# A transformer layer on graphs: work reordered around the second attention's end, and the hi part of late h blocks written by ScalarE

## The chip, the cores and the metric

The kernel runs on the 8 cores of one Trainium2 chip. Each core gets 16 of the 128 graphs, all weights, and writes its own part of the output; the cores don't talk to each other. The metric is the device time of one execution in microseconds, that of the slowest core. Engines: TensorE (PE), VectorE (DVE), ScalarE (ACT), GpSimd (POOL), and SyncE (SP), which issues the loads.

## What is computed

One pre-norm transformer layer on 128 graphs of 64 nodes with 512 features, 8 heads of 64, a hidden size of 2048, and attention masked by each graph's adjacency:

```python
nx = _layernorm(x, ln1_g, ln1_b)
q, k, v = nx @ Wq + bq, nx @ Wk + bk, nx @ Wv + bv         # split into 8 heads
scores = where(adj, q k^T / sqrt(64), -1e9)                # per graph and head
out = softmax(scores) v
x = x + out @ Wo + bo
nx = _layernorm(x, ln2_g, ln2_b)
return x + gelu(nx @ W1 + b1) @ W2 + b2
```

All of it is float32. x is (128, 64, 512).

## The kernel before

**Products.** A float32 operand is split into a hi part (rounded to the type fp32r) and a lo part (the rest, `raw - hi`), and a product is three matmuls: hi x lo, hi x hi, lo x hi (`three`, L1135 to L1137). So each operand needs a hi copy (on ACT for weights and transposed rows, L593, L615, L681, L689; on DVE for h, L944) and a subtraction for the lo part (POOL for weights, L470 and L512; DVE for the rest, L884, L922, L946, L965).

**Tiles and stages.** A core's 1024 tokens are two tiles of 512, each four blocks of 128 (two graphs). Blocks are numbered 0 to 7. The norms are numbered 0 to 7 for the first and 8 to 15 for the second, so norm 12 is that of block 4. First come norm, Q, K and V of tile 0, then tile 1's beside the attention of blocks 0 to 3 (the first attention), then the second attention (blocks 4 to 7) beside the first tile's W1 product (`first_hidden_pair`, `hidden_half`), then both tiles' MLP. That MLP uses sums of quarters of W1 and of the normed rows, so that fewer products do: `sums` and `left_lo` on POOL with `left_hi` on ACT make the weight parts (groups `left` 0 to 7), `right_sum`, `right_lo` on DVE and `right_hi` on ACT the row parts (T2, T3, T4, T1, B22); PE's `p6`, `p7`, `p4`, `p5`, `p3` are products of six matmuls, whose results DVE adds up (`u2`, `u3`, `c21`, `c22`, `c12`) to blocks of the hidden layer, c = 0 to 7.

**h and down.** There are 32 h blocks of 128 x 512, r = 0 to 31: 16 chunks of the hidden layer for each tile. For each, ACT makes the gelu (`gelu`, L666 and L673), DVE the hi copy and the lo part (`cut_h`, L944 and L946) into two alternating buffers, and PE adds its product with W2 into four PSUM banks (`down`, twelve matmuls). The hi copy of block r must wait until `down(r - 2)` has read the buffer (`mlp_done`, `acc_done`). The first eight `gelu` are of the first tile, directly from `stash`; from the ninth on they come behind `c21`, `c22` or `c12`. `LEAD` is the number of `down` steps ahead of the loop of `p6`, `p7` and `p4` that is written out for PE at L1446.

**Order.** Every engine runs one instruction list, written out by hand, in order; between engines there are only waits on counters. The lists around the change are: on POOL the calls from `norm_power(SUBS + 3)` to `sums(1)` (L546 to L563), with `norm_power(m)` giving 1/sqrt of norm m's variance (L464); on ACT the loop of the second attention and the gelus behind it (L773 to L844); on DVE the loop over n from `apply_mask` to `mean_and_variance` (L1065 to L1073) and the `cut_h`, `right_sum`, `right_lo` and `c21` calls behind it; on PE `first_hidden_pair` (L1271) and the loops at L1444 to L1450. In the attention, PE does `scores`, DVE mask, shift and division (`apply_mask`, `shift`, `divide`), ACT the exponential, PE the transposes (`transpose_probs`) and the product with v (`attend`), ACT and DVE split the result (`out_o`, `lo_o`), PE multiplies by Wo (`project_out`), and DVE adds the residual (`residual`, L931), from which norm 8 and on are made (`row_stats`, `mean_and_variance`, `normalise`).

**Banks.** `ps_unit` has two PSUM banks, used in turn in the order of `STREAM`; a step waits until its bank's last content is out (`await_bank`). So `hidden_half(7, 0)` waits for `residual(6)`.

## Time and profile before

| what | us |
|---|---|
| median of 3 runs | 312.49 |
| their range | 312.43 to 332.18 |
| profiled execution, its own time | 311.96 |
| its span on the slowest core (6 of 0 to 7) | 310.4 |
| PE busy in the span | 291.0 (94%) |
| DVE busy | 197.8 (64%) |
| ACT busy | 128.7 (41%) |
| POOL busy | 158.8 (51%) |

Spans of the eight cores lie between 307.7 and 310.4 us. All times inside the kernel count from the span's start. In the rows L12 is line 12 of the kernel. Matmuls are pipelined and their ends are modelled, so a busy PE isn't PE at its peak; the distance from start to start is the better measure. Idle time of an engine that bounds nothing costs nothing.

### The profile page before, as it was taken

How to read it: one execution, taken by the hardware profiler on the slowest of the kernel's cores; microseconds unless marked ns; L12 is line 12 of the kernel's file. 1: busy time of each engine (PE TensorE's matmuls, PEld its weight loads, DVE VectorE, ACT ScalarE, POOL GpSimd, SP SyncE). 2: the span in 40 equal slices, each digit the busy share in tenths (PEclk: the TensorE clock that was granted, in tenths of full speed). 3: DMA queues.
4: the chain of work that ended last, by engine and by line, in shares of the span. 5: the costliest groups of instructions: out<-in, count | busy, mean ns of one | idle time of the engine just before them, and what ended most of it. 6: DMA issues, size and time to landing. Idle time of an engine off the chain costs nothing.

```text
span 310.4 us, 5304 instructions; the slowest of 8 cores (307.7 to 310.4 us)
## 1 busy us (share of the span) xinstructions
PE 291.0 (94%) x1741; PEld 234.6 (76%) x1741; DVE 197.8 (64%) x295; ACT 128.7 (41%) x250; POOL 158.8 (51%) x128
## 2 busy tenths in 40 slices
PE   5799999999999899699895899999999999999995
PEld 5688887777887677478774677888888878888884
DVE  2748613567664647474699996579857887444443
ACT  2477379233466565257856504223223331111100
POOL 1526954960070019556348799858829998000000
PEclk9699999999999999899999599999999999999999
DMA  6999000003030000340694000304174030000003
GB/s 173 314 249 239 29 2 1 0 8 132 2 120 20 0 2 2 101 135 3 173 207 164 0 0 2 103 0 136 34 217 145 26 123 1 0 3 0 0 0 137
DMA packets 16299, 23.31 MB, mean 75 GB/s; under 512 B 1416, under 2 KB 8720, under 8 KB 16272
## 3 DMA queue, kind: packets, MB, share of 16 engines
q1 hardware_dynamic: 16256, 22.96, 25.4%
q8 instruction: 15, 0.25, 0.3%
q14 instruction: 12, 0.10, 0.1%
q10 hardware_dynamic: 16, 0.00, 0.0%
HBM read 20.86 MB, written 2.10 MB: 74 GB/s over the span
## 4 chain that ended last, share of the span: by engine, by line
PE 74%; DVE 8%; issue 7%; ACT 6%; POOL 3%; DMA 1%; DVEq 0%; ACTq 0%; POOLq 0%
PE ps_unit L1135 11%; PE ps_unit L1137 10%; PE ps_unit L1136 10%; PE ps_unit L1194 4%; PE ps_pair L1135 4%; PE ps_o L1135 4%; PE ps_o L1136 4%; PE ps_o L1137 4%; PE ps_pair L1137 4%; PE ps_pair L1136 4%; ACT zT_full L606 2%; PE ps_pT L1137 2%; PE ps_pT L1135 2%; PE ps_pT L1136 2%; DVE h_hi L944 2%
## 5 line engine op out<-in xcount | busy, mean ns | idle before, releaser
L470 POOL TENSOR_TENSOR w_lo<-w_raw,w_hi 128x512 fp32r<-128x512 f32 x24 | 33.0, 1391 | 31.8 <-ACT w_hi L593 31.8
L489 POOL TENSOR_TENSOR left_raw<-left_raw,left_raw 128x512 f32<-128x512 f32 x24 | 35.3, 1479 | 1.7
L512 POOL TENSOR_TENSOR left_part<-left_raw,left_part 128x512 fp32r<-128x512 f32 x20 | 30.0, 1523 | 11.4 <-ACT left_part L681 11.4
L464 POOL TENSOR_TENSOR rstd<-var_eps,neg_half 128x1 f32<-128x1 f32 x16 | 9.5, 598 | 41.1 <-DVE var_eps L862 40.9
L946 DVE TENSOR_TENSOR h_lo<-h,h_hi 128x512 fp32r<-128x512 f32 x24 | 28.3, 1179 | 2.5
L673 ACT ACTIVATE h<-h,cols_sb 128x512 f32<-128x512 f32 x16 | 11.5, 719 | 38.4 <-DVE h L980 36.1
L944 DVE CAST h_hi<-h 128x512 fp32r<-128x512 f32 x24 | 16.8, 701 | 13.6 <-PE ps_o L1137 11.3
L1135 PE MATMUL ps_o<-w_lo,h_hi 128*128 128x512 f32 x64 | 25.4, 397 | 0.0
L1136 PE MATMUL ps_o<-w_hi,h_hi 128*128 128x512 f32 x64 | 25.4, 397 | 0.0
L1137 PE MATMUL ps_o<-w_hi,h_lo 128*128 128x512 f32 x64 | 25.3, 395 | 0.0
L681 ACT ACTIVATE left_part<-left_raw 128x512 fp32r<-128x512 f32 x20 | 11.6, 622 | 22.7 <-POOL left_raw L489 22.7
L673 ACT ACTIVATE snap<-snap,cols_sb 128x512 f32<-128x512 f32 x8 | 5.8, 721 | 32.1 <-DVE snap L988 32.1
L1135 PE MATMUL ps_pair<-w_lo,h_hi 128*128 128x512 f32 x32 | 13.1, 411 | 6.1 <-DVE h_lo L946 6.0
L1135 PE MATMUL ps_unit<-wo_lo,oT_hi 128*128 128x512 f32 x32 | 13.1, 410 | 2.8 <-DVE oT_lo L922 2.7
L884 DVE TENSOR_TENSOR zT_lo<-zT_full,zT_hi 128x512 fp32r<-128x512 f32 x8 | 5.5, 692 | 15.7 <-ACT zT_hi L615 15.7
L869 DVE TENSOR_SCALAR z<-rows,moments,rstd 128x512 f32<-128x512 f32 x12 | 11.1, 922 | 6.5 <-POOL rstd L464 6.5
L931 DVE TENSOR_TENSOR rows<-ps_unit,rows 128x512 f32<-128x512 f32 x8 | 5.5, 691 | 14.8 <-PE ps_unit L1137 14.8
L855 DVE BATCH_NORM_STATS2 stats<-rows 128x6 f32<-128x512 f32 x16 | 11.1, 692 | 6.1 <-DMA rows<-x 5.2
L606 ACT ACTIVATE yT_full<-ps_zT,cols_sb 128x128 f32<-128x128 f32 x32 | 12.0, 460 | 6.2 <-PE ps_zT L1207 6.2
L1136 PEld LDWEIGHTS ps_o<-w_hi,h_hi 128*128 128x128 f32 x64 | 12.3, 192 | 2.7
L1137 PEld LDWEIGHTS ps_o<-w_hi,h_lo 128*128 128x128 f32 x64 | 12.3, 192 | 2.7
L1135 PEld LDWEIGHTS ps_o<-w_lo,h_hi 128*128 128x128 f32 x64 | 12.3, 192 | 2.6
(185 smaller groups left out, 839.7 us busy)
## 6 DMA issues: line engine op xcount, KB each, us to landing
left_raw<-W SPq DMA_DIRECT2D x28, 256.0 KB, 4.0
w_raw<-W SPq DMA_DIRECT2D x16, 256.0 KB, 6.4
rows<-x SPq DMA_DIRECT2D x8, 256.0 KB, 7.3
w_raw<-W SPq DMA_DIRECT2D x2, 1024.0 KB, 5.5
out<-rows SPq DMA_DIRECT2D x8, 256.0 KB, 2.2
wv_raw<-Wv SPq DMA_DIRECT2D x4, 256.0 KB, 5.4
wq_raw<-Wq SPq DMA_DIRECT2D x4, 256.0 KB, 7.4
wk_raw<-Wk SPq DMA_DIRECT2D x4, 256.0 KB, 7.7
```

Source lines behind the costliest of these rows:

```text
L470: pool.tensor_tensor(lo, raw, hi.bitcast(FP32), ALU.subtract).then_inc(w_ready_pool, 1)
L489: pool.tensor_tensor(out[:, :, :], a[:, :, :], b[:, :, :], sign).then_inc(left_sums, 1)
L512: pool.tensor_tensor(lo[:, :, :], raw[:, :, :], hi[:, :, :].bitcast(FP32), ALU.subtract)\
L606: act.activation(full[:, c, :], turned(m)[:, c, :], ACT.Identity, bias=beta_col[:, c:c + 1], scale=g_col[:, c:c + 1]).then_inc(zT_full_rea ...
L673: ins = act.activation(h_rows(r), h_rows(r), ACT.Gelu, bias=b1_col[:, c:c + 1])
L681: act.activation(hi[:, :, :], raw[:, :, :], ACT.Copy).then_inc(left_hi_ready, 1)
L944: dve.tensor_copy(h_hi[:, q % 2, :], h_rows(q)).then_inc(h_hi_ready, 1)
L946: dve.tensor_tensor(h_lo[:, q % 2, :], h_rows(q), h_hi[:, q % 2, :].bitcast(FP32), ALU.subtract)\
L1135: pe.matmul(ps, lhs_hi, rhs_lo, start=start, stop=False, skip_group_check=adds_on)
L1136: pe.matmul(ps, lhs_hi, rhs_hi, start=False, stop=False, skip_group_check=adds_on)
L1137: return pe.matmul(ps, lhs_lo, rhs_hi, start=False, stop=stop, skip_group_check=adds_on)
L1194: ins = pe.matmul(ps_unit[t % 2][:, :], (zT_hi, zT_lo)[lhs][0][:, c, own], wv[rhs][:, c, :], start=k == 0, stop=k == len(products) - 1)
```

## The change

**PE.** In `first_hidden_pair` the chunks take turns: two passes of chunk 0, two of chunk 1, then the last pass of each, and each chunk waits for its bank only ahead of its own first pass. `LEAD` grows from 6 to 7. The loop over c begins with `p6`, `p7` of c = 0 and 1, then `p4(0)`, `down(7)`, `p4(1)`; from c = 2 on it runs as before.

**POOL.** The power of norm 12 moves between the cuts of W1's second quarter, that of norm 13 behind `sums(0)`; the cuts of W2 chunks 4 and 5 move ahead of the power of norm 15. Ahead of `sums(1)` stands a new wait, for four `right_ready`, that is until T2 and T3 are split.

**ACT.** The cuts (hi copies) of W2 chunks 2 to 7 move: 2 and 3 behind `left_hi(0)`, 4 and 5 between `out_o(7)` and `stash(6)`, 6 and 7 behind `gelu(2)`. From the ninth block on ACT also writes the hi part behind the gelu (`gelu_and_hi`), with the waits that DVE had, and `left_hi(2)` moves behind the tenth block.

**DVE.** In the second attention `lo_o(n)` stands ahead of `normalise`, and the first `right_sum` (norm 12's columns) between `divide(7)` and `residual(6)`. `cut_h(7)` stands ahead of the loop over c, `cut_h(8)` behind `c21(0)`. From the ninth block on `cut_h` is only the lo part, which waits for ACT.

```diff
--- before.py
+++ after.py
@@ -56,7 +56,7 @@
 PAIRS = FC // 2
-LEAD = PAIRS - 2
+LEAD = PAIRS - 1
 def w2_chunk(r):
@@ -293,6 +293,7 @@
         b2_added = sem("b2_added")
         h_ready = sem("h_ready")
         h_hi_ready = sem("h_hi_ready")
+        late_h_hi_ready = sem("late_h_hi_ready")
         h_parts_ready = sem("h_parts_ready")
         mlp_done = sem("mlp_done")
         acc_done = sem("acc_done")
@@ -546,20 +547,22 @@
             norm_power(SUBS + 3)
             for k in range(KC):
                 cut_lo(W1_CHUNK + KC + k)
+                if k == 1:
+                    norm_power(SUBS + SL)
                 if k < SL - 1:
                     add_bv(SL + 1 + k)
-            norm_power(SUBS + SL)
             cut_lo(W2_CHUNK)
             cut_lo(W2_CHUNK + 1)
+            sums(0)
             norm_power(SUBS + SL + 1)
-            sums(0)
             left_lo(0)
             norm_power(SUBS + SL + 2)
-            cut_lo(W2_CHUNK + 2)
-            cut_lo(W2_CHUNK + 3)
+            for c in range(2, 6):
+                cut_lo(W2_CHUNK + c)
             norm_power(SUBS + SL + 3)
-            for c in range(4, 8):
-                cut_lo(W2_CHUNK + c)
+            cut_lo(W2_CHUNK + 6)
+            cut_lo(W2_CHUNK + 7)
+            pool.wait_ge(right_ready, KC)
             sums(1)
             left_lo(1)
             cut_lo(W2_CHUNK + 8)
@@ -672,6 +675,17 @@
                     c = w2_chunk(r)
                     ins = act.activation(h_rows(r), h_rows(r), ACT.Gelu, bias=b1_col[:, c:c + 1])
                 ins.then_inc(h_ready, 1)
+            def gelu_and_hi(r):
+                gelu(r)
+                i, k = (r - 2) // FC, (r - 2) % FC
+                if k == FC - 1:
+                    act.wait_ge(acc_done, SL * (i + 1))
+                else:
+                    act.wait_ge(mlp_done, (FC - 1) * i + k + 1)
+                act.wait_ge(h_ready, r + 1)
+                act.activation(h_hi[:, r % 2, :], h_rows(r), ACT.Copy).then_inc(late_h_hi_ready, 1)
             def left_hi(j):
@@ -783,28 +797,29 @@
                 out_o(n)
                 if t < SL - 1:
                     exps(n + 1)
+                else:
+                    cut_hi(W2_CHUNK + 4)
+                    cut_hi(W2_CHUNK + 5)
                 stash(2 * t)
                 if t == 1:
                     cut_hi(W2_CHUNK)
                     cut_hi(W2_CHUNK + 1)
                 if t == SL - 1:
-                    cut_hi(W2_CHUNK + 2)
-                    cut_hi(W2_CHUNK + 3)
                     gelu(0)
                 stash(2 * t + 1)
                 if t == SL - 2:
                     left_hi(0)
+                    cut_hi(W2_CHUNK + 2)
+                    cut_hi(W2_CHUNK + 3)
             gelu(1)
             full_zT(SUBS + SL + 2)
             gelu(2)
-            cut_hi(W2_CHUNK + 4)
-            cut_hi(W2_CHUNK + 5)
+            cut_hi(W2_CHUNK + 6)
+            cut_hi(W2_CHUNK + 7)
             gelu(3)
             full_zT(SUBS + SL + 3)
             gelu(4)
-            cut_hi(W2_CHUNK + 6)
-            cut_hi(W2_CHUNK + 7)
             right_hi("T2")
             gelu(5)
             right_hi("T3")
@@ -815,33 +830,33 @@
             cut_hi(W2_CHUNK + 8)
             cut_hi(W2_CHUNK + 9)
-            left_hi(2)
-            gelu(8)
+            gelu_and_hi(8)
             cut_hi(W2_CHUNK + 10)
             cut_hi(W2_CHUNK + 11)
-            gelu(9)
+            gelu_and_hi(9)
+            left_hi(2)
             right_hi("T1")
             cut_hi(W2_CHUNK + 12)
-            gelu(10)
+            gelu_and_hi(10)
             right_hi("B22")
             cut_hi(W2_CHUNK + 13)
-            gelu(11)
+            gelu_and_hi(11)
             left_hi(3)
-            gelu(12)
+            gelu_and_hi(12)
             cut_hi(W2_CHUNK + 14)
             cut_hi(W2_CHUNK + 15)
-            gelu(13)
-            gelu(14)
+            gelu_and_hi(13)
+            gelu_and_hi(14)
             left_hi(4)
-            gelu(15)
+            gelu_and_hi(15)
             left_hi(5)
-            gelu(16)
+            gelu_and_hi(16)
             left_hi(6)
-            gelu(17)
-            gelu(18)
+            gelu_and_hi(17)
+            gelu_and_hi(18)
             left_hi(7)
             for q in range(19, TILES * FC):
-                gelu(q)
+                gelu_and_hi(q)
         @block.vector
@@ -935,14 +950,13 @@
                 dve.wait_ge(h_ready, q + 1)
                 if q == 0:
                     dve.wait_ge(pv_done, SL)
-                if q >= 2:
-                    i, c = (q - 2) // FC, (q - 2) % FC
-                    if c == FC - 1:
-                        dve.wait_ge(acc_done, SL * (i + 1))
-                    else:
-                        dve.wait_ge(mlp_done, (FC - 1) * i + c + 1)
-                dve.tensor_copy(h_hi[:, q % 2, :], h_rows(q)).then_inc(h_hi_ready, 1)
-                dve.wait_ge(h_hi_ready, q + 1)
+                if q < PAIRS:
+                    if q >= 2:
+                        dve.wait_ge(mlp_done, q - 1)
+                    dve.tensor_copy(h_hi[:, q % 2, :], h_rows(q)).then_inc(h_hi_ready, 1)
+                    dve.wait_ge(h_hi_ready, q + 1)
+                else:
+                    dve.wait_ge(late_h_hi_ready, q - PAIRS + 1)
                 dve.tensor_tensor(h_lo[:, q % 2, :], h_rows(q), h_hi[:, q % 2, :].bitcast(FP32), ALU.subtract)\
                    .then_inc(h_parts_ready, 1)
@@ -1065,15 +1079,16 @@
             for n in range(SL, SUBS - 1):
                 apply_mask(n + 1)
                 shift(n + 1)
+                lo_o(n)
                 if n > SL:
                     normalise(SUBS + n - 1)
-                lo_o(n)
                 divide(n + 1)
+                if n == SUBS - 2:
+                    right_sum(SUBS + SL)
                 residual(n)
                 row_stats(SUBS + n)
                 mean_and_variance(SUBS + n)
             normalise(2 * SUBS - 2)
-            right_sum(SUBS + SL)
             lo_o(SUBS - 1)
             right_sum(SUBS + SL + 1)
             cut_h(0)
@@ -1095,13 +1110,18 @@
             cut_h(6)
             right_lo("T4", 0)
             right_lo("T4", 1)
-            for c in range(PAIRS):
-                if c:
-                    c21(c - 1)
+            cut_h(7)
+            for c in range(2):
                 u2(c)
                 u3(c)
-                cut_h(LEAD + 1 + c)
+            c21(0)
+            cut_h(8)
+            for c in range(2, PAIRS):
+                c21(c - 1)
+                u2(c)
+                u3(c)
+                cut_h(LEAD + c)
                 if c in (3, 4):
                     right_lo("T1", c - 3)
                 if c in (5, 6):
@@ -1270,12 +1290,12 @@
             def first_hidden_pair():
-                for q in range(2):
-                    await_bank(("hidden", q))
-                for lhs, rhs in ((0, 0), (1, 0), (0, 1)):
-                    if lhs == 0:
-                        pe.wait_ge((zT_hi_ready, zT_ready)[rhs], SUBS + SL)
-                    for q in range(2):
+                for q, passes in ((0, ((0, 0), (1, 0))), (1, ((0, 0), (1, 0))), (0, ((0, 1),)), (1, ((0, 1),))):
+                    for lhs, rhs in passes:
+                        if lhs == 0 and rhs == 0:
+                            await_bank(("hidden", q))
+                        if q == 0 and lhs == 0:
+                            pe.wait_ge((zT_hi_ready, zT_ready)[rhs], SUBS + SL)
                         for k in range(KC // 2):
                             if q == 0 and lhs == 1:
                                 await_weight(pe, W1_CHUNK + k)
@@ -1443,10 +1463,16 @@
             turn(SUBS + SL + 3)
             for r in range(2, LEAD):
                 down(r)
-            for c in range(PAIRS):
+            for c in range(2):
                 p6(c)
                 p7(c)
-                down(LEAD + c)
+            p4(0)
+            down(LEAD)
+            p4(1)
+            for c in range(2, PAIRS):
+                p6(c)
+                p7(c)
+                down(LEAD - 1 + c)
                 p4(c)
             for c in range(2):
                 p5(c)
```

## Rows read from the trace of the kernel before

**Rows 1.** The page's chain that ended last: share of the span by engine.

```profile
PE 74%; DVE 8%; issue 7%; ACT 6%; POOL 3%; DMA 1%; DVEq 0%; ACTq 0%; POOLq 0%
```

**Rows 2.** Busy time by stretch: PE, PEld, DVE, ACT, POOL (instructions), clock, DMA.

```profile
130.00:190.00 60.00, 53.03 (x310) 41.74 (x309) 46.87 (x67) 32.23 (x65) 38.24 (x29) 0.92 0.31 88
190.00:307.00 117.00, 116.74 (x515) 96.11 (x513) 75.27 (x96) 27.36 (x44) 59.47 (x41) 1.00 0.18 55
```

**Rows 3.** Timeline, PE's resumptions: start, length, work, in brackets idle before, releaser.

```profile
107.11 1.17 PE L1284 MATMUL ps_unit<-yT_hi,w_hi 128*128 128x512 f32 x4 [1.14 <-ACT v L623]
...
128.24 0.47 PE L1135 MATMUL ps_unit<-wo_lo,oT_hi 128*128 128x512 f32 x1 [2.75 <-DVE oT_lo L922]
...
154.87 0.47 PE L1135 MATMUL ps_pair<-w_lo,h_hi 128*128 128x512 f32 x1 [0.92 <-DVE h_lo L946]
...
171.99 0.77 PE L1135 MATMUL ps_pair<-w_lo,h_hi 128*128 128x512 f32 x1 [4.64 <-DVE h_lo L946]
...
186.63 0.47 PE L1135 MATMUL ps_unit<-T_lo,left_part 128*128 128x512 f32 x1 [1.10 <-DVE h L976]
...
251.07 0.47 PE L1135 MATMUL ps_pair<-w_lo,h_hi 128*128 128x512 f32 x1 [0.26 <-DVE h_lo L946]
```

**Rows 4.** Timeline of PE, steps of the hidden pair, attention, down and p6.

```profile
109.96 0.60 PE L1231 MATMUL ps_pT<-ident,probs 128*128 128x128 f32 x4
...
132.63 0.62 PE L1231 MATMUL ps_pT<-ident,probs 128*128 128x128 f32 x4
...
190.81 0.39 PE L1135 MATMUL ps_pair<-w_lo,h_hi 128*128 128x512 f32 x1
...
194.89 0.39 PE L1135 MATMUL ps_unit<-T_lo,left_part 128*128 128x512 f32 x1
...
303.55 0.39 PE L1135 MATMUL ps_pair<-w_lo,h_hi 128*128 128x512 f32 x1
```

**Rows 5.** Timeline of ACT: yT_hi, v, oT_hi of block 5, first gelu.

```profile
104.96 0.63 ACT L615 ACTIVATE yT_hi<-yT_full 128x512 fp32r<-128x512 f32 x1
...
106.07 0.60 ACT L623 ACTIVATE v<-ps_unit 128x512 f32<-128x512 f32 x1
...
122.67 0.66 ACT L645 ACTIVATE oT_hi<-ps_o 128x256 fp32r<-128x256 f32 x2
...
152.56 0.63 ACT L666 ACTIVATE h<-h 128x512 f32<-128x512 f32 x1
```

**Rows 6.** Timeline of POOL: a power, left_lo(0), two cuts, sums(1).

```profile
125.26 0.54 POOL L464 TENSOR_TENSOR rstd<-var_eps,neg_half 128x1 f32<-128x1 f32 x1
...
142.33 3.78 POOL L512 TENSOR_TENSOR left_part<-left_raw,left_part 128x512 fp32r<-128x512 f32 x3 [2.21 <-ACT left_part L681]
...
164.19 2.76 POOL L470 TENSOR_TENSOR w_lo<-w_raw,w_hi 128x512 fp32r<-128x512 f32 x2 [3.90 <-ACT w_hi L593]
...
166.92 4.27 POOL L489 TENSOR_TENSOR left_raw<-left_raw,left_raw 128x512 f32<-128x512 f32 x3
```

**Rows 7.** Timeline of DVE: statistics, lo_o, residual, right_sum alone and beside POOL.

```profile
119.75 0.15 DVE L862 TENSOR_SCALAR var_eps<-moments 128x1 f32<-128x1 f32 x1
...
127.23 0.74 DVE L922 TENSOR_TENSOR oT_lo<-ps_o,oT_hi 128x256 fp32r<-128x256 f32 x2
...
143.78 0.69 DVE L931 TENSOR_TENSOR rows<-ps_unit,rows 128x512 f32<-128x512 f32 x1 [2.46 <-PE ps_unit L1137]
...
145.66 0.15 DVE L862 TENSOR_SCALAR var_eps<-moments 128x1 f32<-128x1 f32 x1
...
161.29 0.42 DVE L954 TENSOR_TENSOR yT_full<-yT_full 128x256 f32<-128x256 f32 x1
...
164.29 1.51 DVE L955 TENSOR_TENSOR yT_full<-yT_full 128x256 f32<-128x256 f32 x1
```

**Rows 8.** Timeline of DVE: the last block's hi and lo parts.

```profile
301.78 0.43 DVE L944 CAST h_hi<-snap 128x512 fp32r<-128x512 f32 x1 [1.50 <-PE ps_o L1137]
...
302.31 0.69 DVE L946 TENSOR_TENSOR h_lo<-snap,h_hi 128x512 fp32r<-128x512 f32 x1
```

## The prediction

> **What bounds the kernel now.** I read four views. The page's chain of waits says that TensorE (PE) carries 74% of the chain that ends last, VectorE (DVE) 8%, ScalarE (ACT) 6% and GpSimd (POOL) 3% [rows 1]. The busy times by stretch then show two regimes: from 190 to 307 us PE is busy 116.74 of 117, so that only its number of matmuls counts there; from 130 to 190 it is busy 53.03 of 60 at a mean clock of 0.92, with DVE busy 46.87 [rows 2]. So I looked for PE's holes. In the timeline the resumption after each has an idle time and its releaser: 1.14 us at 107.11 (a copy of ACT), 2.75 at 128.24 (DVE's `oT_lo`), 0.92 at 154.87 and 4.64 at 171.99 (DVE's `h_lo`), 1.10 at 186.63 (DVE's `u3`), and 0.26 at 251.07 [rows 3]. Last, PE's pace: a `down` of twelve matmuls and a product of six take 194.89 - 190.81 = 4.08 us, 0.227 each, so a `down` takes 2.72 [rows 4]. After the hole of 2.75 the twelve of `project_out(5)` took 132.63 - 128.24 = 4.39 [rows 3, 4]: in this stretch the clock was for a time granted at its lower level (1.2 of 2.4 GHz), as the mean of 0.92 shows [rows 2]. A hole of 2.75 thus cost 1.67 more, while around the holes of 1.1 I take none, since their neighbours keep the pace. "Shift" below is the time of an instruction after the change less its time now.
>
> **First hidden pair: shift -1.0.** PE now waits for both banks before its first matmul: the copy of `v` ends at 106.07 + 0.60 = 106.67, and PE goes on 0.44 later [rows 3, 5]. After the change chunk 0 waits for its own, earlier bank and for `yT_hi`, whose copy ends at 104.96 + 0.63 = 105.59 [rows 5]; with the same 0.44 its four matmuls start at 106.03 and lie in the hole. Eight remain from 107.11: 8 x 0.227 + 0.08 of restart puts the next transposes at 109.0, not 109.96 [rows 4]. ACT's snapshots behind it move along. If nothing else followed, this alone would be 0 to 1.2.
>
> **`lo_o` before `normalise`, the power earlier on POOL: shift -5.3.** The hole of 2.75 is DVE's queue: `oT_hi` is there at 122.67 + 0.66, but `lo_o(5)` stands behind `normalise(12)`, which waits for POOL's power at 125.26; that waits behind weights and `add_bv`, though its variance was there at 119.75 + 0.15 [rows 5, 6, 7]; so `lo_o(5)` comes only at 127.23. With `lo_o` first, `oT_lo` is ready near 122.8 (times less 1.0), and `project_out(5)` needs it at 124.4. So the hole goes, 2.75 + 0.16 (a matmul's modelled 0.39 overlaps the next by that), and the slow clock's 1.67: 4.5. The next in the way is the softmax: `normalise(12)` now lies between `lo_o` and `divide(6)`, beside POOL's continuous work. I work out `probs` for 127.3, where PE would be at 127.05. 1.0 + 4.5 - 0.25 = 5.3. The power moved past two `add_bv` and two cuts costs these 0.55, with `attend(7)` some 15 us away.
>
> **What POOL does to DVE.** Beside an idle POOL a 128x256 sum of `right_sum` takes 0.42; in the five POOL instructions from 164.19 to 171.2 each takes 1.51 [rows 6, 7]: one DVE operation gets through per POOL operation. A residual that reads PSUM keeps its 0.69 even beside `left_lo` [rows 6, 7]. The Trainium skill, in "SBUF — State Buffer" (section "SBUF: two separate sides"), says that a DVE operation with two SBUF inputs and a GpSimd one exclude each other for whole instructions; by that rule each such sum could take one whole POOL operation and its own time, 1.26 + 0.42 = 1.68, so seven collisions would cost 1.2 more than by the row, and the change would end at 303.4, inside my forecast.
>
> **`right_sum(12)` before `residual(6)`: +1.2.** This speaks against the change. `sums(0)` moves ahead of the power of block 13 on POOL, which comes near 134.0; `normalise(13)` and `divide(7)` follow until 136.6, in time for PE's transposes at 138.1. Then four sums stand before `residual(6)`, and POOL's three `left_lo(0)` (3.78 in all [rows 6]) run from 137.0. If two sums get through before, the other two end at 140.6, the residual at 141.35, and `hidden_half(7,0)`, which needs the residual's bank at 140.4, starts at 141.6: 1.2 late. If three get through it is 0, if one, 2.45. I take the middle. Shift -4.1.
>
> **The way to `down(0)`: +1.2.** Now PE waits 0.92 there, for the table load and `gelu(0)` (ready at 153.19 [rows 5]). After, gelu is early: the cuts of two weights leave its front. But DVE is late. From 141.35: statistics to the variance 1.3 [rows 7] = 142.7; the power 0.8 with the handover = 143.5; `normalise(14)` behind a cut of POOL, 145.2; `lo_o(7)` 0.74 [rows 7] = 146.0; four `right_sum(13)` beside POOL's cuts of W2+3 to 5, 4.45 = 150.45; `cut_h(0)` 0.43 + 0.1 + 0.69 [rows 8] = 151.7; PE 0.25 later, 151.95 against 154.87. Shift -2.9; PE, due at 153.8 - 4.1 = 149.7, waits 2.2. If right_sum(13) meets no POOL work, 2.8 of this goes; if the wait lowers the clock as that of 2.75 did, 1.6 is added. `cut_h(1)` behind `residual(7)` and `cut_h(2)` behind `normalise(15)` lose 0.2 more: `down(2)` at 158.9, shift -2.7.
>
> **`down(4)` and its 4.64: shift -7.3.** The hole of 4.64 is `right_sum(15)` and `cut_h(4)` beside POOL's cuts and `sums(1)` [rows 3, 6, 7]. One `right_sum` is now done earlier, the cuts of W2+6 and 7 end near 157.5, and POOL then waits for four `right_ready`, so that DVE runs alone: `right_sum(14)` 1.6, `cut_h(3)` 1.2, `right_sum(15)` 1.6, `cut_h(4)` 1.2, with 0.35 of handover from 158.65 to 164.45. `down(4)` starts at 164.7, where PE is due at 164.55; now it is 171.99.
>
> **From there to the end: shift -10.3.** From 171.99 to `p6(2)` at 194.89 PE needs 22.90 [rows 3, 4], of which seven groups of twelve matmuls (four `down`, six half-size products) are 7 x 2.72 = 19.04. The other 3.86 are the slow clock and the 1.10 before `p4(0)`. After the change `p6(1)` and `p7(1)` cover `u3(0)`, and the 2.2 us hole is earlier; POOL, released by `right_lo("T3")`, meets `cut_h(6)`, which I price at 0.75, and 0.1 for a restart. 164.7 + 19.04 + 0.85 = 184.6, against 194.89: -10.3.
>
> **The hi part on ACT: 0.** 24 casts leave DVE; each costs ACT 0.63 (the copy to `yT_hi`, same shape [rows 5]) for 0.43 [rows 8]. PE is full there [rows 2]. A hi part waits for the `down` two before; then 0.1 + 0.63 + 0.13 + 0.69 + 0.25 = 1.8, while PE has at least one `down`, 2.72. Up to the sixteenth block that wait is over before gelu's input is there. What queues behind it on ACT is the next gelu and `left_hi`; POOL waits for those, with over 3 us to spare on the S1 and S4 parts, 0.9 to 1.5 on `left_lo(3)`. At the end, `h_hi` starts at 301.78 and `down(31)` at 303.55 [rows 4, 8]: 301.78 + 0.63 + 0.13 + 0.69 + 0.25 = 303.48, just in time (bounds 0 to +0.3). The 0.26 at 251.07 is the only gain, 0 to 0.4. The Trainium skill, in "VectorE: DVE Perf Modes" (section "The TRN2 errata — SBUF-src ops pay a fixed extra latency per instruction"), prices 512 elements at (224 + 512) / 1.2 GHz = 0.61 on ACT; the row's 0.63 decides. DMA: no transfer is added, and each is issued by the same event, earlier by the shift.
>
> **Sum.** -1.0 - 4.3 + 1.2 + 1.2 + 0.2 - 4.6 - 3.0 = -10.3. The profiled execution took 311.96, which gives 301.7; the median of the three is 312.49, so I predict 302.2.
>
> **Rivals.**
> A, the pile-up is worse: one sum before `left_lo` (+1.25), the clock falls after `down(0)`'s wait (+1.6), half a us elsewhere: -7, or 305.5. For it: DVE is busy 46.87 of 60 [rows 2]. Chance 0.13.
> B, no pile-up: `residual(6)` in time (-1.2), `right_sum(13)` free of POOL (-1.5): -13, or 299.5. For it: phases of 0.3 us decide. Chance 0.13.
> C, POOL becomes the bound: held until `right_ready`, it has `left_lo(3)` some 1 us before `p6(6)`, near 211; 2 us late gives 304.2. Against it: from 130 to 307 it is busy 38.24 + 59.47 of 177 [rows 2]. Chance 0.08.
> D, slower: the hi part's handover from PE to ACT to DVE. A pair of `down` leaves 5.4 us for a chain of 1.8; from 5.9 on, each of 24 blocks would lose 0.5, 12 us in all: 314. ACT is busy 27.36 of 117 there [rows 2], so nothing speaks for it but that ACT's queue is in order. Chance 0.03.
> E, the order only moves the waits: each hole filled on PE comes back as a DVE wait, -3 to -6: 308. Against it: POOL's gate. Chance 0.06.
> My forecast (-8.5 to -12) has the remaining 0.57.
>
> **How the numbers follow.** A measurement of this kernel tells about 2%, 6.2 us, from no change: the border is 306.2. Forecast, B, C and most of A are beyond it: 0.88; E and the rest 0.09; D 0.03. The range goes from B with `cut_h(6)` free (298.5) to A with one us more (306.5).
>
> **What would show it.** Right: PE at 109.0, 127.3 and about 164.7 for the transposes of blocks 4 and 6 and for `down(4)`; no hole above 1 us but near 141 and 150; clock 1.00 after 130. Wrong: a mean clock below 0.97 from 130 to 190, `h_lo` waiting for ACT behind 190, or `p6(6)` released by POOL's `left_part`.

## The result and the profile after

The changed kernel takes 300.44 us (median of 4, 299.98 to 300.91) against 312.43: a ratio of 0.9626 [0.9595, 0.9656], 12.0 us less, for a forecast of 302.2. All medians and ratios from here on leave out executions that were disturbed, with one half of the chip at a lower clock. The profiled execution took 299.98 (before: 311.96), its slowest core is again core 6, with a span of 298.3 (before: 310.4); all rows below are of core 6 unless another is named.

The page after: busy times, and the chain that ended last.

```profile
PE 286.0 (96%) x1741; PEld 231.3 (78%) x1741; DVE 176.7 (59%) x271; ACT 142.5 (48%) x274; POOL 157.2 (53%) x128
...
PE 80%; DVE 5%; issue 5%; ACT 4%; DMA 3%; POOL 2%; SPq 0%; DVEq 0%; ACTq 0%; POOLq 0%
```

PE's share of the chain rose from 74% to 80% [rows 1]. DVE's busy time fell by 21 us (197.8 to 176.7), ACT's rose by 14. Busy time by stretch, after, in the columns of [rows 2]:

```profile
130.00:190.00 60.00, 55.67 (x306) 44.61 (x305) 46.99 (x68) 34.20 (x67) 37.36 (x29) 1.00 0.35 101
190.00:296.00 106.00, 104.88 (x463) 86.52 (x461) 52.39 (x66) 36.89 (x60) 57.45 (x41) 1.00 0.18 57
138.00:150.00 12.00, 9.33 (x71) 7.15 (x70) 10.68 (x14) 8.06 (x16) 8.62 (x7) 1.00 0.25 79
```

The clock is whole (0.92 before [rows 2]), and PE idles 4.3 us from 130 to 190 instead of 7. DVE is as busy there as it was (46.99 against 46.87), although the stretch now holds more of the program. PE's timeline after, at the steps that the prediction named:

```profile
105.23 0.70 PE L1304 MATMUL ps_unit<-yT_hi,w_hi 128*128 128x512 f32 x2
...
108.12 0.60 PE L1251 MATMUL ps_pT<-ident,probs 128*128 128x128 f32 x4
...
126.25 0.60 PE L1251 MATMUL ps_pT<-ident,probs 128*128 128x128 f32 x4
...
142.07 0.47 PE L1155 MATMUL ps_unit<-yT_lo,w_hi 128*128 128x512 f32 x1 [2.67 <-DVE rows L946]
...
151.71 0.47 PE L1155 MATMUL ps_pair<-w_lo,h_hi 128*128 128x512 f32 x1 [1.28 <-DVE h_lo L960]
...
158.50 0.47 PE L1155 MATMUL ps_pair<-w_lo,h_hi 128*128 128x512 f32 x1 [0.21 <-DVE h_lo L960]
...
164.04 0.39 PE L1155 MATMUL ps_pair<-w_lo,h_hi 128*128 128x512 f32 x1
...
183.20 0.39 PE L1155 MATMUL ps_unit<-T_lo,left_part 128*128 128x512 f32 x1
...
294.49 0.39 PE L1157 MATMUL ps_o<-w_hi,h_lo 128*128 128x512 f32 x1
```

Of the holes before [rows 3] those of 1.14, 2.75, 4.64, 1.10 and 0.26 are gone; 1.28 stand at `down(0)` instead of 0.92, and 2.67 at `hidden_half(7,0)` are new, both of DVE's making. Behind 158.50 none is over 0.2. Before 54 us, where nothing was changed, this execution is already 0.6 ahead of the one before (a step at 54.01 then starts at 53.41 now), so 0.6 of each shift below isn't the change's:

| step | predicted shift | measured | less 0.6 |
|---|---|---|---|
| transposes(4) | -1.0 | 108.12 - 109.96 = -1.84 | -1.2 |
| transposes(6) | -5.3 | 126.25 - 132.63 = -6.38 | -5.8 |
| down(0) | -2.9 | 151.71 - 154.87 = -3.16 | -2.6 |
| down(2) | -2.7 | 158.50 - 161.62 = -3.12 | -2.5 |
| down(4) | -7.3 | 164.04 - 171.99 = -7.95 | -7.3 |
| p6(2) | -10.3 | 183.20 - 194.89 = -11.69 | -11.1 |
| last matmul | -10.3 | 294.49 - 306.72 = -12.23 | -11.6 |

(161.62 and 306.72 are the starts of `down(2)` and of the last matmul in the trace of before.)

Now the two holes. DVE after, from `divide(7)` to `residual(6)`, and the sums of blocks 6 and 7 later:

```profile
135.83 0.69 DVE L931 TENSOR_TENSOR probs<-probs,rowrec 128x512 f32<-128x512 f32 x1
136.44 1.52 DVE L968 TENSOR_TENSOR yT_full<-yT_full 128x256 f32<-128x256 f32 x1
137.88 1.51 DVE L969 TENSOR_TENSOR yT_full<-yT_full 128x256 f32<-128x256 f32 x1
139.31 1.48 DVE L971 TENSOR_TENSOR t_raw<-yT_full 128x256 f32<-128x256 f32 x1
140.90 0.43 DVE L973 TENSOR_TENSOR yT_full<-yT_full,t_raw 128x256 f32<-128x256 f32 x1
141.24 0.68 DVE L946 TENSOR_TENSOR rows<-ps_unit,rows 128x512 f32<-128x512 f32 x1
...
158.16 0.42 DVE L968 TENSOR_TENSOR yT_full<-yT_full 128x256 f32<-128x256 f32 x1
...
161.17 0.42 DVE L969 TENSOR_TENSOR yT_full<-yT_full 128x256 f32<-128x256 f32 x1
```

POOL after, in the same time, with the new wait on `right_ready`:

```profile
135.88 4.64 POOL L513 TENSOR_TENSOR left_part<-left_raw,left_part 128x512 fp32r<-128x512 f32 x3 [1.70 <-ACT left_part L695]
...
143.93 5.59 POOL L471 TENSOR_TENSOR w_lo<-w_raw,w_hi 128x512 fp32r<-128x512 f32 x4
...
167.33 4.69 POOL L490 TENSOR_TENSOR left_raw<-left_raw,left_raw 128x512 f32<-128x512 f32 x3 [10.17 <-DVE T_lo L979]
```

Three sums of `right_sum(12)` pair off with the three `left_lo(0)`, 1.5 us each, the fourth runs alone in 0.43, and `residual(6)`, for which PE waits, stands behind them. Beside the waiting POOL (10.17 us) every sum takes 0.42: this is what filled the hole of 4.64. The Trainium skill, in "SBUF — State Buffer" (section "SBUF: two separate sides"), has the second of two such operations blocked for the whole of the first; by that rule a sum would take an estimated 1.26 + 0.42 = 1.68. The rows say 1.48 to 1.52, and the rows decide.

### The profile page after: what moved, and what is told of

Same layout as the page of the kernel before. It is cut to its first block, busy times and chain, and to the rows that moved or that the text cites. A ratio compares the mean times of both kernels' runs of the same rounds, so it can differ in the third digit from the quotient of the medians.

```text
span 298.3 us, 5329 instructions; the slowest of 8 cores (293.1 to 298.3 us)
## 1 busy us (share of the span) xinstructions
PE 286.0 (96%) x1741; PEld 231.3 (78%) x1741; DVE 176.7 (59%) x271; ACT 142.5 (48%) x274; POOL 157.2 (53%) x128
## 4 chain that ended last, share of the span: by engine, by line
PE 80%; DVE 5%; issue 5%; ACT 4%; DMA 3%; POOL 2%; SPq 0%; DVEq 0%; ACTq 0%; POOLq 0%
PE ps_unit L1155 12%; PE ps_unit L1157 11%; PE ps_unit L1156 11%; PE ps_o L1157 5%; PE ps_o L1155 5%; PE ps_o L1156 5%; PE ps_pair L1155 5%; PE ps_pair L1157 4%; PE ps_pair L1156 4%; PE ps_unit L1214 3%; PE ps_pT L1155 2%; PE ps_pT L1157 2%; PE ps_pT L1156 2%; ACT zT_full L609 2%; DMA left_raw<-W 1%
## 5 line engine op out<-in xcount | busy, mean ns | idle before, releaser
L960 DVE TENSOR_TENSOR h_lo<-h,h_hi 128x512 fp32r<-128x512 f32 x24 | 23.5, 980 | 21.5 <-ACT h_hi L688 20.6
L513 POOL TENSOR_TENSOR left_part<-left_raw,left_part 128x512 fp32r<-128x512 f32 x20 | 28.5, 1448 | 7.1 <-ACT left_part L695 7.1
L688 ACT ACTIVATE h_hi<-h 128x512 fp32r<-128x512 f32 x16 | 10.1, 632 | 24.8 <-PE ps_o L1157 23.7
L695 ACT ACTIVATE left_part<-left_raw 128x512 fp32r<-128x512 f32 x20 | 11.6, 621 | 19.5 <-POOL left_raw L490 19.5
L960 DVE TENSOR_TENSOR h_lo<-snap,h_hi 128x512 fp32r<-128x512 f32 x8 | 5.9, 742 | 17.1 <-ACT h_hi L688 17.1
L1155 PE MATMUL ps_unit<-yT_lo,w_hi 128*128 128x512 f32 x28 | 11.9, 424 | 2.7 <-DVE rows L946 2.7
L870 DVE BATCH_NORM_STATS2 stats<-rows 128x6 f32<-128x512 f32 x16 | 11.1, 692 | 5.4 <-DMA rows<-x 4.6
L596 ACT ACTIVATE w_hi<-w_raw 128x512 fp32r<-128x512 f32 x24 | 13.8, 623 | 0.0
```

Of the source, the lines that this page charges most:

```text
L513: pool.tensor_tensor(lo[:, :, :], raw[:, :, :], hi[:, :, :].bitcast(FP32), ALU.subtract)\
L596: act.activation(hi, raw, ACT.Copy).then_inc(w_hi_ready, 1)
L695: act.activation(hi[:, :, :], raw[:, :, :], ACT.Copy).then_inc(left_hi_ready, 1)
L870: dve.bn_stats(stats[:, m, :], rows[:, m % SUBS, :]).then_inc(stats_ready, 1)
L960: dve.tensor_tensor(h_lo[:, q % 2, :], h_rows(q), h_hi[:, q % 2, :].bitcast(FP32), ALU.subtract)\
L1155: pe.matmul(ps, lhs_hi, rhs_lo, start=start, stop=False, skip_group_check=adds_on)
```

## The experiments

Twelve kernels: each is the changed one with one or two things different, but e7, which starts from the kernel before. The kernel before took 312.38 beside e1 to e4, 311.71 beside e5 to e8, 311.29 beside e9 to e11 and 311.94 beside e12, so ratios are compared. The last column is the sum of all idle times in brackets in PE's timeline behind 100 us, lowest and highest of the eight cores.

| run | edit | us | ratio to before | PE's waits |
|---|---|---|---|---|
| before | | 312.43 | 1 | 10.9 to 11.8 |
| changed kernel | | 300.44 | 0.9626 [0.9595, 0.9656] | 1.1 to 4.3 |
| e1 | late hi part back on DVE | 303.57 | 0.9720 [0.9686, 0.9754] | 3.8 to 6.0 |
| e2 | right_sum(12) behind residual(6) | 297.91 | 0.9535 [0.9511, 0.9559] | 1.3 to 2.0 |
| e3 | no wait of POOL for right_ready | 306.25 | 0.9805 [0.9776, 0.9835] | 4.6 to 7.9 |
| e4 | old first pair | 302.05 | 0.9669 [0.9632, 0.9706] | 2.3 to 5.4 |
| e5 | power of norm 12 late | 300.88 | 0.9633 [0.9567, 0.9699] | 1.9 to 4.9 |
| e6 | normalise ahead of lo_o | 300.27 | 0.9614 [0.9553, 0.9674] | 2.9 to 4.3 |
| e7 | before, with the hi part on ACT alone | 311.67 | 1.0000 [0.9975, 1.0025] | 10.6 to 11.7 |
| e8 | old LEAD and its loop | 300.35 | 0.9622 [0.9549, 0.9695] | 1.1 to 4.2 |
| e9 | e5 and e6 together | 301.43 | 0.9687 [0.9653, 0.9722] | 3.6 to 3.8 |
| e10 | e2, and two cuts of POOL later | 298.95 | 0.9602 [0.9568, 0.9637] | 2.3 to 2.9 |
| e11 | e1, gelu(17) ahead of left_hi(6) | 302.50 | 0.9715 [0.9676, 0.9754] | 3.8 to 6.2 |
| e12 | e11, and gelu(19), (20) ahead of left_hi(7) | 300.56 | 0.9623 [0.9585, 0.9662] | 1.3 to 4.2 |

**e1: the hi part.**

```diff
-            gelu_and_hi(8)
+            gelu(8)
...
-                else:
-                    dve.wait_ge(late_h_hi_ready, q - PAIRS + 1)
...
+                dve.tensor_copy(h_hi[:, q % 2, :], h_rows(q)).then_inc(h_hi_ready, 1)
```

> The changed kernel with the hi part of every h block back on DVE; all else as changed (300.44 us). Theory (PE is full behind 183 us, so the hand-over of the hi part is worth only the hole of 0.26 to 0.42 us before down(17)): 300.4 to 301.2 us, with that hole back. Rival (taking 24 casts off DVE carries part of the gain): 302.5 us or more, with PE waiting for h_lo at several places behind 183 us.

It took 3.1 us more: the theory fell, and the rival's time came, though not by its many small waits. PE's timeline of e1 has one new hole, of 1.87 to 1.90 us on all eight cores:

```profile
240.97 0.47 PE L1144 MATMUL ps_pair<-w_lo,h_hi 128*128 128x512 f32 x1 [1.89 <-DVE h_lo L949]
```

It is ahead of `down(17)`. On core 6 that step starts 2.0 later than in the changed kernel (240.97 against 238.96), and the last matmul 3.8 later (298.25 against 294.49): the other 1.7 are the clock, granted at 0.68 from 240 to 245 in e1 and at 1.00 in the changed kernel. ACT and DVE of e1 in front of it:

```profile
236.47 0.63 ACT L683 ACTIVATE left_part<-left_raw 128x512 fp32r<-128x512 f32 x1 [2.52 <-POOL left_raw L489]
237.00 0.71 ACT L675 ACTIVATE snap<-snap,cols_sb 128x512 f32<-128x512 f32 x1
```

```profile
237.88 1.28 DVE L947 CAST h_hi<-snap 128x512 fp32r<-128x512 f32 x1 [1.71 <-ACT snap L675]
239.26 1.56 DVE L949 TENSOR_TENSOR h_lo<-snap,h_hi 128x512 fp32r<-128x512 f32 x1
```

`gelu(17)` (at 237.00) stands on ACT behind `left_hi(6)`, which waits for POOL's sum; the hi and lo parts come behind that, beside POOL, at 1.28 and 1.56 instead of 0.43 and 0.69 [rows 8]. The changed kernel's ACT at the same place:

```profile
235.03 0.63 ACT L695 ACTIVATE left_part<-left_raw 128x512 fp32r<-128x512 f32 x1 [2.63 <-POOL left_raw L490]
235.57 0.71 ACT L676 ACTIVATE snap<-snap,cols_sb 128x512 f32<-128x512 f32 x1
236.37 0.63 ACT L688 ACTIVATE h_hi<-snap 128x512 fp32r<-128x512 f32 x1
```

Two things differ: the hi part no longer shares with POOL (0.63), and POOL releases this copy, the second of `left_hi(6)`, 1.44 earlier. POOL of the changed kernel and then of e1, at `left_lo(4)`, shows that most of this lead is there already:

```profile
220.37 2.98 POOL L513 TENSOR_TENSOR left_part<-left_raw,left_part 128x512 fp32r<-128x512 f32 x2 [1.10 <-ACT left_part L695]
...
221.63 3.09 POOL L512 TENSOR_TENSOR left_part<-left_raw,left_part 128x512 fp32r<-128x512 f32 x2 [2.63 <-ACT left_part L683]
```

POOL waits there for ACT's `left_hi(4)`, which stands behind `gelu(14)`, and that waits for DVE's `c21(6)`; DVE starts it at 217.47 without the casts, and at 219.47 with them.

In the kernel before the same copy of `left_hi(6)` started later:

```profile
246.04 0.63 ACT L681 ACTIVATE left_part<-left_raw 128x512 fp32r<-128x512 f32 x1 [2.25 <-POOL left_raw L489]
```

PE was due at `down(17)` at 250.81, 4.8 later; in e1 PE is due at 239.08, 2.6 later. PE moved up by 11.7 and POOL's chain by 9.6: the slack of 2.2 was spent by the rest of the change.

**e7: the same part alone, in the kernel before.** Its diff is that of the change in `cut_h`, `gelu_and_hi` and the gelus that use it.

> The kernel before with only the hi part of h moved to ACT from the ninth block on (left_hi(2) stays ahead of gelu(8)). Theory (on its own the hand-over is worth the hole of 0.26 us before down(17); the 3 us that its removal cost in the changed kernel come from POOL being nearer to PE there): 311.8 to 312.6 us against 312.5. Rival (the 24 casts cost about 3 us in any order): 309 to 310 us.

Nothing that can be measured, as forecast. The same edit is worth 0 in one surrounding and 3 us in the other.

**e11, e12: only ACT's order.** Against e1:

```diff
-            left_hi(6)
             gelu(17)
+            left_hi(6)
             gelu(18)
+            gelu(19)        # e12 has these two as well
+            gelu(20)
             left_hi(7)
```

> The changed kernel with the hi part of late blocks back on DVE (303.59 us with that alone), and on ACT gelu(17) ahead of left_hi(6). Theory (those 3 us were one place: gelu(17) stood on ACT behind left_hi(6), which waits for POOL's sums(6), so that DVE's cast and subtraction came late and beside POOL): gelu(17) runs near 231, the hole ahead of down(17) goes, and the time is 300.2 to 301.0 us. Rival (DVE beside POOL has too little time for both hi and lo parts, wherever gelu stands): the hole comes back at down(17) or a neighbour, 302 us or more.

> The changed kernel with the hi part of late blocks on DVE, and on ACT gelu(17) ahead of left_hi(6) and gelu(19), gelu(20) ahead of left_hi(7). With the first of these alone the hole left down(17) and came back at down(19) as 1.52 us, where gelu(19) stands behind left_hi(7). Theory (what the hi part on ACT buys is only that DVE's two steps fit between a gelu that waits behind POOL and its down; with the gelus ahead of the weights nothing is left to buy): no hole over 0.3 us behind 160, time 300.0 to 301.0 us. Rival (DVE beside POOL is short of time for both parts wherever the gelus stand): a hole over 1 us again between 230 and 260, 302 us or more.

With the first swap alone the hole left `down(17)`, but came back at `down(19)`, whose gelu stands behind `left_hi(7)`: 1.51 to 1.56 on all eight cores. The time, 302.50, and the place are those that its rival named; e12 tells the two apart. PE of e11, core 1:

```profile
250.06 0.47 PE L1144 MATMUL ps_pair<-w_lo,h_hi 128*128 128x512 f32 x1 [1.52 <-DVE h_lo L949]
```

With both swaps the large hole is gone (core 7 keeps one of 0.37 at 216.65 and one of 0.35 at 240.38) and the ratio is that of the changed kernel, 0.9623, with the hi part on DVE. So e11's theory had the mechanism and missed its second place. DVE has time for both parts; what cost 3 us was a gelu queued behind a POOL wait, and on some cores the clock behind that hole. The hi part on ACT cures it, and so does ACT's order.

**e2, e10: the order around residual(6).**

```diff
-                if n == SUBS - 2:
-                    right_sum(SUBS + SL)
                 residual(n)
                 row_stats(SUBS + n)
                 mean_and_variance(SUBS + n)
+            right_sum(SUBS + SL)
             normalise(2 * SUBS - 2)
```

> The changed kernel with right_sum(12) moved behind residual(6) and its statistics. Theory (the sums, caught beside POOL's left_lo(0), hold up residual(6), the variance of norm 14 and all of DVE's work to cut_h(0)): no wait of PE for residual(6) (now 1.74 to 2.67 us on seven of eight cores), down(0) 1.5 to 3 us earlier, 297.5 to 299 us. Rival (the four sums must be done before cut_h(0) anyway, so the wait only moves to down(0)): the wait at down(0) grows from 1.28 to 3 us or more, 300 to 301 us.

2.5 us faster than the changed kernel, as expected, and the fastest of all; the highest sum of PE's waits falls from 4.3 to 2.0. DVE of e2 (core 4, its slowest):

```profile
138.40 0.69 DVE L946 TENSOR_TENSOR rows<-ps_unit,rows 128x512 f32<-128x512 f32 x1 [0.98 <-PE ps_unit L1156]
...
140.39 0.97 DVE L968 TENSOR_TENSOR yT_full<-yT_full 128x256 f32<-128x256 f32 x1
141.28 0.41 DVE L969 TENSOR_TENSOR yT_full<-yT_full 128x256 f32<-128x256 f32 x1
```

The residual now waits for PE, not PE for it, and the sums begin in the time in which DVE would wait for POOL's power (0.80 us in the changed kernel). No core has the hole at `hidden_half(7,0)`. At `down(0)` PE still waits 0.74; e10 went after that:

```diff
-            for c in range(2, 6):
+            for c in range(2, 4):
                 cut_lo(W2_CHUNK + c)
             norm_power(SUBS + SL + 3)
-            cut_lo(W2_CHUNK + 6)
-            cut_lo(W2_CHUNK + 7)
+            for c in range(4, 8):
+                cut_lo(W2_CHUNK + c)
```

> The changed kernel with right_sum(12) behind residual(6), as in the run that took 297.92 us, and with the cuts of W2 chunks 4 and 5 on POOL behind the power of norm 15, as in the kernel before, so that right_sum(13) meets two cuts fewer. Theory (what is left of the wait at down(0), 0.6 to 0.8 us, is right_sum(13) beside POOL's cuts): the wait goes, 296.9 to 297.6 us. Rival (the collision moves to right_sum(14) and cut_h(2), and POOL comes to sums(1) no earlier): down(2) to down(4) wait instead, 297.8 to 299 us.

The rival's time came. The sums of `right_sum(13)` ran alone, at 0.41 to 0.43, but DVE met the four cuts at `cut_h(2)` and the first of `right_sum(14)`. PE of e10, core 3:

```profile
151.76 0.47 PE L1154 MATMUL ps_pair<-w_lo,h_hi 128*128 128x512 f32 x1 [0.52 <-DVE h_lo L960]
...
156.21 0.47 PE L1154 MATMUL ps_pair<-w_lo,h_hi 128*128 128x512 f32 x1 [1.04 <-DVE h_lo L960]
...
159.97 0.47 PE L1154 MATMUL ps_pair<-w_lo,h_hi 128*128 128x512 f32 x1 [0.76 <-DVE h_lo L960]
```

The waits at `down(1)` to `down(3)` add up to 2.3. The first is not POOL's: `cut_h(1)` stands behind `residual(7)`, which waits for PE, and runs unhindered (0.43 and 0.69). The two cuts do belong where the change puts them.

**e3: POOL's wait.**

```diff
-            pool.wait_ge(right_ready, KC)
             sums(1)
```

> The changed kernel without POOL's wait for four right_ready ahead of sums(1). Theory (the gate keeps POOL off while DVE makes right_sum(14), right_sum(15) and cut_h(3) to cut_h(5)): a wait of 3 to 4.6 us comes back at down(4) or down(5), 303.5 to 306 us. Rival (it was right_sum(12) and cut_h(7) being placed elsewhere that removed the hole of 4.64): 300 to 301.5 us, no wait above 1 us there.

5.8 us slower: the largest single part. The hole is smaller than the 4.64 of before, spread, and earlier than expected, at `down(2)` and `down(3)`. PE of e3, core 1, its slowest:

```profile
159.67 0.47 PE L1154 MATMUL ps_pair<-w_lo,h_hi 128*128 128x512 f32 x1 [1.10 <-DVE h_lo L959]
164.53 0.47 PE L1154 MATMUL ps_pair<-w_lo,h_hi 128*128 128x512 f32 x1 [1.87 <-DVE h_lo L959]
```

These two and one of 0.29 at 174.83 are new, 3.3 in all; its others (0.83, 1.74, 1.29) some cores of the changed kernel have too. Core 1's span of 303.5 is 5.2 above the changed kernel's longest. Of this 3.3 are these holes, and an estimated 1.7 are the clock, granted at 0.76 from 165 to 172 behind the second hole (7 x 0.24) and at 1.00 in the changed kernel. That leaves 0.2. To POOL itself the wait of 10.17 costs little: on core 6 its next work, `left_lo(1)`, starts at 172.89 with it and at 170.59 without, as POOL then waits 8.90 there for ACT's copies.

**e4: the first pair.** The body of `first_hidden_pair` is that of the kernel before.

> The changed kernel with the first hidden pair in its former order. Theory (the pair's 1.0 to 1.3 us is passed on to the end, since DVE, ACT and POOL move along with PE): a wait of about 1.14 us at the pair, 301.4 to 301.8 us. Rival (the gain is swallowed by the wait for residual(6) at hidden_half(7,0), which is then shorter): 300.4 us.

The wait of 1.14 on ACT's `v` is back (at 106.01). The time is 1.6 more by the medians, 1.3 by the ratios: the forecast term of 1.0, and a little. The two intervals overlap, so the time alone would not show it; the hole does.

**e5, e6, e9: the early power and lo_o first.**

```diff
-                if k == 1:                       # e5, e9
-                    norm_power(SUBS + SL)
...
+            norm_power(SUBS + SL)
             cut_lo(W2_CHUNK)
...
-                lo_o(n)                          # e6, e9
                 if n > SL:
                     normalise(SUBS + n - 1)
+                lo_o(n)
```

> The changed kernel with POOL's power of norm 12 in its former place, behind all cuts of W1 and add_bv; lo_o still ahead of normalise. Theory (both halves of the edit are needed: with lo_o first, a late power holds up normalise(12) and, behind it, divide(6)): PE waits 1 to 2 us at the transposes of block 6 instead of at project_out(5), 301.4 to 303 us. Rival (lo_o first is all of it): 300 to 300.8 us, no wait there.

> The changed kernel with normalise ahead of lo_o as formerly; the power of norm 12 stays early. Theory: no wait at project_out(5), since the power is there in time, but one of about 1.6 us at project_out(6), as the power of norm 13 comes behind sums(0) at 134; the wait at hidden_half(7,0) shrinks by as much, for right_sum(12) sets it, and DVE's chain is longer by lo_o's 0.75: 300.5 to 301.5 us. Rival (normalise ahead of lo_o brings the former hole back at project_out(5)): a wait of 1 us or more there, 302 us or more.

> The changed kernel with two parts undone at once: the power of norm 12 back behind the cuts of W1, and normalise(12) back ahead of lo_o(5). Each of the two alone cost nothing in time. Theory (either one is enough to keep project_out(5) fed, and both undone bring back the hole of 2.75 us ahead of it): a wait of 2 to 3 us on lo_o at project_out(5), near 123.5; with the slower clock behind it and part of it swallowed by the later wait at hidden_half(7,0), 301.5 to 304.5 us. Rival (the early gate and the shorter queue of DVE swallow it all, since DVE sets the time of hidden_half(7,0) anyway): 300.0 to 301.2 us, with no wait left at hidden_half(7,0).

Alone neither costs a time that can be measured; in both the wait of the theory came without its time. e5 waits 1.05 to 1.09 at `transposes(6)` on all cores; five of them then lose only 0.6 to 0.9 at `down(0)` and nothing at `hidden_half(7,0)` (sum 1.9 to 2.2), cores 0, 1 and 6 keep the holes behind it (3.5 to 4.9). e6 waits 0.74 to 2.36 at `project_out(6)`, and by so much less behind it. What PE waits at one place it needn't at the next, since DVE's chain sets both. Undone together they bring the hole of 2.75 [rows 3] back on every core, and the one at `hidden_half(7,0)` goes: the sum of the waits, 3.6 to 3.8, is no larger than the changed kernel's. So the theory's hole came, and the rival's end of the later one too. Still 1.9 us are lost by the ratios (0.9687 - 0.9626; the intervals just meet), and the clock is what differs: from 120 to 136 it is 0.79 on core 1, which has the longest span, and 0.89 on four others. e9's PE on cores 1 and 3:

```profile
126.44 0.77 PE L1154 MATMUL ps_unit<-wo_lo,oT_hi 128*128 128x512 f32 x1 [2.74 <-DVE oT_lo L936]
...
126.88 0.47 PE L1154 MATMUL ps_unit<-wo_lo,oT_hi 128*128 128x512 f32 x1 [2.75 <-DVE oT_lo L936]
```

**e8: LEAD.** LEAD, the loop of `p6`, `p7`, `down`, `p4` and DVE's order there as in the kernel before.

> The changed kernel with LEAD = 6 and the former order of p6, p7, down and p4, and DVE's order to match. Theory (DVE is now early enough: u3(0) ends near 174.0, before down(6) ends at 175): no wait at p4(0), 300.0 to 300.9 us. Rival (the new order of p6, p7 and p4 removed the 1.10 us): a wait of about 1.1 us at p4(0), 301.4 us or more.

No wait at `p4(0)`, and the same time: this part of the change is worth nothing that can be measured here.

## Why the prediction came out as it did

**Pace, first pair, and the hole of 2.75: right.** transposes(4) and (6) came 0.2 and 0.5 earlier than forecast. Of the hole of 1.14 I kept 0.14 back for a restart, and I held PE at `transposes(6)` back by 0.25 for `probs`; the trace shows neither.

**right_sum(12): mis-sized.** "If two sums get through before ... I take the middle" gave a wait of 1.2; none got through, three collided, and core 6 waited 2.67, over the highest of my three cases. POOL's `left_lo(0)` started at 135.88, not 137.0, as ACT's copies were there earlier. Of the 1.5 by which the wait is longer, 0.5 are DVE's (`hidden_half(7,0)` at 142.07 instead of 141.6); the other 1.0 is PE, due at 139.40 instead of 140.4. e2 confirms the sign and the cause. The cores differ, and the count of sums decides: on core 0 three get through at 0.42 before POOL starts at 134.25, and there is no hole; on cores 1, 5 and 7 one does, and the wait is 1.74 to 1.85, not the 2.45 of my case. On cores 2 to 4 none does and two collide (1.74); PE waits 0.82 or 0.83 there ahead of `transposes(7)` as well, where I had `probs` in time.

**down(0): the sum right, its split not.** 151.95 was forecast, 151.71 came. DVE's chain had the steps that I named, with two of the sums of `right_sum(13)` at 1.51 beside POOL's cuts. But it began 0.6 late (`residual(6)` ended at 141.92) and ended 0.2 early (151.46 instead of 151.7), since most steps were 0.1 to 0.3 shorter than I had counted; that the two errors cancel is luck. What PE lost one step earlier it no longer lost here (1.28 instead of 2.2).

**down(4): right.** 164.04 against 164.7, all but the 0.6 of the start. (The steps that I listed from 158.65 add up to 5.95 and end at 164.60, not 164.45, a slip of 0.15.) `p6(2)` came 0.8 earlier than that allows: from `down(4)` it took 183.20 - 164.04 = 19.16, the 19.04 of the pace and 0.12, so the 0.75 for `cut_h(6)` beside POOL was hidden: its subtraction took 1.60 instead of 0.69, and PE did not wait for it.

**LEAD: credited for something that it doesn't do.** The 1.10 ahead of `p4(0)` [rows 3] was to go because "`p6(1)` and `p7(1)` cover `u3(0)`". e8 has no such wait in the old order: DVE, no longer late, clears it by itself.

**The hi part on ACT: the step that failed.** "The 0.26 at 251.07 is the only gain, 0 to 0.4." It is a gain of 3 us within the changed kernel (e1): 1.9 of waiting, and the clock behind it. I priced the edit in the old time table, where its worth can't be told from 0 (e7). But the rest of the change pulls PE up by 11 us, and POOL, busy 57.45 of 106 behind 190, only by some 9.6 without the edit; a gelu queued behind `left_hi(6)` then decides `down(17)`. I checked POOL's lateness at `p6(6)` alone (rival C), and ACT's queue for what stands behind the hi part, not for what stands ahead of the gelu. The forecast total doesn't suffer, as what I left out is a loss that the edit prevents.

**The rivals.** A's collision came, without its falling clock: behind 2.67 us of idling the clock stayed at 1.00. B's time (299.5) is nearer than my forecast, but neither of its reasons holds on core 6: `residual(6)` was late, and `right_sum(13)` met POOL. Only core 0, which does not set the time, had `residual(6)` free. On core 6 the trace beats my -10.3 by 1.9: 0.6 is the start of the execution, 0.8 lies between `down(4)` and `p6(2)`, and 0.5 behind `p6(2)`, of which 0.26 is the old hole at 251.07. C, D and E did not: no hole over 0.2 behind 160, POOL's or ACT's. E's idea, that the order only moves the waits, holds for single parts: e5 and e6 show it.

**What each part is worth**, as the loss when it is undone, by the ratios x 312.43: POOL's wait 5.6, the hi part 2.9, the power and `lo_o` together 1.9 (each 0), the first pair 1.3, LEAD 0, and `right_sum(12)` ahead of `residual(6)` -2.8. These add up to 8.9, not 11.7. Each carries an uncertainty of 1 to 2 us, parts can hide one another, as the power and `lo_o` do, and no run undoes ACT's moved cuts of W2 alone.

## What to carry to other kernels

Price each part of a change in the time table that the other parts leave, not in the old one: moving the engine that bounds the time earlier takes slack from every producer that doesn't move with it, and the wait then appears wherever a cheap step is queued behind a wait on that producer. Where two engines slow each other, a wait that keeps one idle for 10 us can be the best part of a change. A step that nobody waits for should stand behind the one that is waited for, above all where its own cost depends on what runs beside it. (Putting `right_sum(12)` back behind `residual(6)`, e2, gives the fastest kernel of all here.)

## What was not expected of the hardware

The same hole lowers the clock on some cores and not on others. In e9 the hole at 126 is 2.69 to 2.75 us on all eight cores; the clock granted from 120 to 136 is 0.79 on core 1, 0.89 on cores 0, 2, 5 and 7, and 1.00 on cores 3, 4 and 6, where the first matmul behind the hole takes 0.47 instead of 0.76 or 0.77. Windows of e9, core 1 and then core 3:

```profile
120.00:136.00 16.00, 13.26 (x107) 10.43 (x107) 8.06 (x14) 6.66 (x14) 10.97 (x10) 0.79 0.26 69
...
120.00:136.00 16.00, 13.25 (x148) 10.22 (x147) 9.67 (x17) 8.21 (x18) 11.42 (x10) 1.00 0.34 107
```

In the kernel before it fell on core 6, in e9 not, behind the same 2.75; in e1 a hole of 1.87 to 1.90 lowered it on cores 0, 5, 6 and 7 (0.66 to 0.68 from 240 to 245) and not on the others, while the changed kernel's 2.67 on core 6 did not. So the length of a hole alone does not tell whether the clock falls, and my 1.67 for it is a price that some cores pay. Why, stays open.
